# Second layer norm behind the dispatch: rows are scattered with their mean and inverse deviation

**Profile.** How to read it: one execution, slowest core, us unless ns; L and a number is a source line. 1 busy time by engine, 2 the same in 40 slices (tenths; PEclk the granted TensorE clock), 3 DMA queues, 4 the chain that set the end, 5 groups by cost and what they waited for, 6 DMA issues and landing times.

```text
span 547.9 us, 8416 instructions
## 1 busy us (share of the span) xinstructions
PE 488.1 (89%) x3123; PEld 411.9 (75%) x3123; DVE 400.3 (73%) x688; ACT 303.5 (55%) x588; POOL 220.4 (40%) x164
## 2 busy tenths in 40 slices
PE   2898988999999999999899706999999999999982
PEld 2666766888888888888687504889898989989772
DVE  6698689999888888862588631618786777878884
ACT  3566674454554455453477701938567595856610
POOL 4888118584444444334037750000414052140634
PEclk9999889999999999999899857999999999999977
DMA  8600029600000000000447866622447183553200
GB/s 220 143 2 1 0 87 317 203 1 1 0 1 1 1 0 2 1 0 1 174 121 167 202 147 203 148 78 77 119 138 204 51 262 75 179 154 115 77 18 15
DMA packets 43297, 50.75 MB, mean 93 GB/s; under 512 B 11433, under 2 KB 34968, under 8 KB 43256
## 3 DMA queue, kind: packets, MB, share of 16 engines
q1 hardware_dynamic: 30536, 40.60, 25.7%
q0 software_dynamic: 12144, 9.08, 7.3%
q10 hardware_dynamic: 576, 0.52, 0.4%
HBM read 29.79 MB, written 22.23 MB: 95 GB/s over the span
## 4 chain that ended last, share of the span: by engine, by line
PE 65%; DVE 11%; ACT 3%; issue 3%; DMA 2%; POOL 1%; POOLq 0%; DVEq 0%; ACTq 0%
PE PS L947 25%; PE PS L901 6%; PE PS L1129 5%; PE PS L1131 5%; PE PS L1130 5%; PE PS L1115 5%; PE PS L1117 5%; PE PS L1116 5%; DMA dispatched_rows<-XY,slot_i 2%; PE PS L1098 1%; ACT rT L746 1%; PE PS L981 1%; ACT XY L758 1%; POOL dispatched_rows L593 1%; DVE OHR L1299 1%
## 5 line engine op out<-in xcount | busy, mean ns | idle before, releaser
L947 PE MATMUL PS<-YS,A 125*125 125x512 f32 x625 | 160.4, 404 | 3.3 <-DVE XY L1341 1.9
L670 ACT ACTIVATE A<-PS 125x500 fp32r<-125x500 f32 (+1 forms) x175 | 90.3, 597 | 83.3 <-PE PS L901 83.2
L947 PEld LDWEIGHTS PS<-YS,A 125*125 125x125 f32 x625 | 112.1, 187 | 28.9 <-ACT A L670 3.8
L604 POOL DMA_INDIRECT out<-yb,tok_i x32 | 52.1, 1627 | 167.5 <-issue 90.8
L1544 DVE TENSOR_TENSOR hid_lo<-hid,hid_hi 128x492 fp32r<-128x492 f32 x64 | 42.6, 667 | 47.9 <-ACT hid_hi L801 47.8
L1129 PE MATMUL PS<-w_hi,hid_hi 128*123 128x256 f32 x256 | 74.5, 291 | 2.0 <-DVE hid_lo L1544 2.0
L796 ACT ACTIVATE hid<-PS,b1c 128x492 f32<-128x492 f32 x64 | 42.8, 670 | 57.0 <-PE PS L1117 48.1
L1131 PE MATMUL PS<-w_hi,hid_lo 128*123 128x256 f32 x256 | 73.1, 285 | 0.0
L1130 PE MATMUL PS<-w_lo,hid_hi 128*123 128x256 f32 x256 | 73.0, 285 | 0.0
L1299 DVE TENSOR_TENSOR OHV<-vT,lane_v 128x3150 bf16<-128x3150 bf16 x25 | 67.9, 2715 | 0.0
L556 POOL TENSOR_TENSOR acc<-acc,dev 125x512 f32<-125x512 f32 x23 | 32.0, 1392 | 78.2 <-ACT dev L707 78.1
(11 more groups left out here) (208 smaller groups left out, 845.7 us busy)
## 6 DMA issues: line engine op xcount, KB each, us to landing
raw<-in_L_ffn_w SPq DMA_DIRECT2D x16, 1024.0 KB, 7.1
dispatched_rows<-empty SPq DMA_DIRECT2D x8, 917.0 KB
tail<-dispatched_rows SPq DMA_DIRECT2D x8, 469.0 KB
R<-dispatched_rows SPq DMA_DIRECT2D x8, 448.0 KB
XY<-in_x SPq DMA_DIRECT2D x5, 560.0 KB
out<-XY SPq DMA_DIRECT2D x5, 448.0 KB
dispatched_rows<-empty SPq DMA_DIRECT2D x8, 90.1 KB
out<-yb,tok_i POOLq DMA_INDIRECT x32, 6.4
```

Of the source, the lines that this page charges most:

```text
L604: pool.indirect_dma_start(out=out, out_offset=bass.IndirectOffsetOnAxis(ap=tok_i[:, e % 2, j:j + 1], axis=0), in_=yb[:, e % 2, j, :], in_o ...
L670: act.activation(A[(t + 1) % 2][:, :, c[0] * CN:(c[0] + n) * CN].rearrange("p q (c w) -> p c q w", w=CN), PS[0:NP, count_bank(t, s), 0:n * ...
L947: mm = pe.matmul(o, A[(t + 1) % 2][:, q, :], YS[:, q].rearrange("p c d -> p (c d)"), start=(i == 0), stop=(i == NT - 1))
```

**Timings so far.**

| | us |
|---|---|
| time, median of 3 runs (lowest to highest) | 547.04 (546.15 to 547.49) |
| the profiled execution's own time / its span | 549.7 / 547.9 |
| TensorE busy | 488.1 (89%) |
| VectorE busy | 400.3 (73%) |
| ScalarE busy | 303.5 (55%) |
| GpSimd busy | 220.4 (40%) |

**Reference program.**

```python
x = x + gnn(layernorm(x), src, dst, ...)        # 3125 nodes x 256, 50000 edges, batch norm, relu
h = layernorm(x)                                # the second norm
logits = h @ gate_w + gate_b                    # 8 experts
probs = softmax(logits); idx = argmax(probs); prb = probs[idx]
pos = cumsum(one_hot(idx)) * one_hot(idx) - 1   # place in the expert's buffer
kept = pos < ceil(1.25 * T / 8)                 # 489 places
buf[idx, pos] = h                               # rows dispatched
y = relu(buf @ w1 + b1) @ w2 + b2               # 256 -> 1024 -> 256 for each expert
x = x + nan_to_num(y[idx, pos] * prb * kept)
```

**Modification.** A dispatched row is now 268 floats: token number, mean, inverse deviation, one empty field, eight logits and the residual row. ScalarE no longer normalises pairs; the un-normalised pair is turned, the gate weights have their column mean taken off beforehand, and VectorE multiplies the logits by the inverse deviation and adds the gate bias. VectorE normalises each expert's rows after they are loaded back. One load an expert, into one of three buffers, stands in place of two loads into one of two. The low halves of the first expert's weights wait for GpSimd's last issue. The filler products ahead of the first expert go from 14 to 9; those in the pair loop stay at two a pair. In the last expert the probabilities are formed ahead of the last results of the expert before.

```diff
-    TOK, LGT, RES = D, D + 4, D + 4 + NX
-    ROW = RES + D
+    ROW = D + 4 + NX + D
+    TOK, MEAN, RSTD, LGT, ROWX = 0, 1, 2, 4, 4 + NX
+    SENT = ROWX + D
...
+        sent = XY[:, :, ROW - SENT:ROW]
...
+            def load_rows(e):
+                rows_of = slots[bass.ds(e * SLOTS, SC), :].rearrange("(p j) c -> p j c", j=4)
                 for a, z in split(SP4, SSPLIT):
+                    sp.dma_start(G[a:z, e % 3], rows_of[a:z]).then_inc(r_ld[e % 3], 16)
...
             sp.wait_ge(scattered, 16 * NT)
-            for b in range(2):
-                load_rows(b, b)
+            load_rows(0)
             weights(1)
-            for b in range(2):
-                load_tail(b, b)
-            sp.wait_ge(out_init, 32 * len(ROUTES))
+            load_rows(1)
+            load_rows(2)
             for e in range(2, NX):
-                sp.wait_ge(r_turned, KD * (e - 1))
-                load_rows(e, e % 2)
                 weights(e)
-                sp.wait_ge(y_ready, 4 * (e - 1))
-                load_tail(e, e % 2)
+                if e + 1 < NX:
+                    sp.wait_ge(rows_normed, 4 * (e - 1))
+                    sp.wait_ge(y_ready, 4 * (e - 1))
+                    load_rows(e + 1)
...
                 pool.wait_ge(slots_ready, n + 1)
-                pool.wait_ge(h2_ready, t1)
...
-                        in_=XY[:, t, :], in_offset=None,
+                        in_=sent[:, t, :], in_offset=None,
                         bounds_check=NX * SLOTS - 1, oob_is_err=False).then_inc(scattered, 16)
+            pool.sem_inc(all_sent, 1)
...
-            def normalize(u):
-                act.wait_ge(nmr2_ready, u + 1)
-                for t in range(*PAIRS[u]):
-                    act.activation(Y[:, t, :], X[:, t, :], ACT.Identity, bias=nmr[:, t:t + 1],
-                                   scale=rstd[:, t:t + 1]).then_inc(h2_ready, 1)
...
+            pe.wait_ge(gate_ld, 32)
+            for k in range(KD):
+                pe.matmul(PS[:, R_BANK, D:D + NX], share[:], wg[:, k], start=(k == 0), stop=(k == KD - 1))
...
-                pe.wait_ge(h2_ready, t1)
+                pe.wait_ge(x2_ready, u + 1)
...
-                        mm = pe.transpose(PS[:, H2_BANK, c * NP:(c + 1) * NP], Y[:, t, k * 128:(k + 1) * 128], idn)
-                mm.then_inc(h2_turned, 1)
+                        mm = pe.transpose(PS[:, H2_BANK, c * NP:(c + 1) * NP], X[:, t, k * 128:(k + 1) * 128], idn)
+                mm.then_inc(xT_turned, 1)
...
             def turn_rows(e):
-                pe.wait_ge(r_ld[e % 2], 32 * (e // 2 + 1))
                 for k in range(KD):
                     for j in range(4):
-                        mm = pe.transpose(PS[:, k, j * SP4:(j + 1) * SP4], R[:, e % 2, j, k * 128:(k + 1) * 128],
+                        if k == 0:
+                            pe.wait_ge(rows_normed, 4 * e + j + 1)
+                        mm = pe.transpose(PS[:, k, j * SP4:(j + 1) * SP4], normed[:, j, k * 128:(k + 1) * 128],
                                           ident[0:SP4, 0:SP4])
...
-            keep_clock(H2_BANK, 14)
+            keep_clock(H2_BANK, 9)
...
-                link(dve.reciprocal(rstd[:, t0:t1], std[:, t0:t1]))
-                dve.scalar_tensor_tensor(out=nmr[:, t0:t1], in0=mv[:, t0:t1, 0], scalar=-1.0, in1=rstd[:, t0:t1],
-                                         op0=ALU.mult, op1=ALU.mult).then_inc(nmr2_ready, 1)
+                dve.reciprocal(sent[:, t0:t1, RSTD], std[:, t0:t1]).then_inc(rstd2_ready, 1)
...
+                link(dve.tensor_tensor(work, logit, wide(sent[:, t0:t1, RSTD]), ALU.mult))
+                link(dve.tensor_tensor(work, work, gate_row[:].to_broadcast([NP, t1 - t0, NX]), ALU.add))
...
+            dve.wait_ge(all_sent, 1)
             for half in range(2):
                 low_part(0, half)
...
+            def norm_rows(e, j0, j1):
+                dve.wait_ge(r_ld[e % 3], 32 * (e // 3 + 1))
+                if e >= 1:
+                    dve.wait_ge(r_turned, KD * e)
+                for j in range(j0, j1):
+                    dve.tensor_scalar(normed[:, j], G[:, e % 3, j, ROWX:], G[:, e % 3, j, MEAN:MEAN + 1],
+                                      G[:, e % 3, j, RSTD:RSTD + 1], ALU.subtract, ALU.mult).then_inc(rows_normed, 1)
...
+            NORM_AT = ((0, 1), (4, 5))
+            norm_rows(0, 0, 4)
             low_rows(0)
             for e in range(NX - 1):
                 for f in range(KF):
                     low_hidden(e, f)
+                    if f in NORM_AT[e == 0]:
+                        j = 2 * NORM_AT[e == 0].index(f)
+                        norm_rows(e + 1, j, j + 2)
...
+            probabilities(e)
+            tokens(e)
             for j in range(2, 4):
                 take_result(e - 1, j)
...
-            probabilities(e)
-            tokens(e)
             for j in range(4):
                 finish(e, j, j + 1)
```

More of the change, by code:

```diff
@@ L101, in gnn_then_moe @@
     keys = nc.dram_tensor("edge_keys", (E,), F32).ap()
-    slots = nc.dram_tensor("dispatched_rows", (NX * SLOTS, ROW), F32).ap()
+    slots = nc.dram_tensor("dispatched_rows", (NX * SLOTS, SENT), F32).ap()
     with ExitStack() as ctx:
@@ L138, in gnn_then_moe @@
         Y = XY[:, :, 0:D]
-        X = XY[:, :, RES:ROW]
+        X = XY[:, :, ROW - D:ROW]
+        sent = XY[:, :, ROW - SENT:ROW]
         Z = Part("z", "z").place("Z", [NP, NT, D])
@@ L172, in gnn_then_moe @@
         OHW = p.place("OHW", [128, CHUNKS, CN], BF16)
-        b2raw = p.place("b2raw", [LO_AT + NX, D + NX])
+        b2raw = p.place("b2raw", [LO_AT + NX, D])
         p = Part("a", "a")
@@ L224, in gnn_then_moe @@
         p = Part("z", "z")
-        R = p.place("R", [SP4, 2, 4, D])
-        tail = p.place("tail", [SP4, 2, 4, ROW - D])
+        G = p.place("G", [SP4, 3, 4, SENT])
+        normed = p.place("normed", [SP4, 4, D])
         yb = p.place("yb", [SP4, 2, 4, D])
@@ L229, in gnn_then_moe @@
         rT = p.place("rT", [128, 2, 2, KD, NP])
-        hT = p.place("hT", [128, 2, 2, KD, NP])
+        xT = p.place("xT", [128, 2, 2, KD, NP])
         def w1_of(a):
@@ L236, in w2_of @@
             return a[:, KD * F:].rearrange("p (k d) -> p k d", k=KF)
-        empty = sb("empty", [SP4, 1, ROW])
+        empty = sb("empty", [SP4, 1, SENT])
         ident = sb("ident", [128, 128])
@@ L258, in gnn_then_moe @@
         bn = sb("bn", [128, 8, KD])
-        b2x = sb("b2x", [LO_AT + NX, D + NX], F32R)
-        ones_r = sb("ones_r", [LO_AT + NX, NP], F32R)
+        b2x = sb("b2x", [LO_AT + NX, D], F32R)
+        share = sb("share", [128, 128])
+        gate_row = sb("gate_row", [NP, 1, NX])
         pick_b2 = sb("pick_b2", [LO_AT + NX, NX], F32R)
@@ L327, in gnn_then_moe @@
         out_init = sem("out_init")
-        var2_ready, std2_ready, nmr2_ready, h2_ready, h2_turned, h2T_ready, logits_done = (
-            sem(s) for s in ("var2_ready", "std2_ready", "nmr2_ready", "h2_ready", "h2_turned", "h2T_ready",
+        gate_centered, var2_ready, std2_ready, rstd2_ready, xT_turned, xT_ready, logits_done = (
+            sem(s) for s in ("gate_centered", "var2_ready", "std2_ready", "rstd2_ready", "xT_turned", "xT_ready",
                              "logits_done"))
@@ L334, in gnn_then_moe @@
         w_hi_ready, w_lo_ready = sem("w_hi_ready"), sem("w_lo_ready")
-        r_ld = [sem(f"r_ld{b}") for b in range(2)]
-        tail_ld = [sem(f"tail_ld{b}") for b in range(2)]
+        r_ld = [sem(f"r_ld{b}") for b in range(3)]
+        rows_normed = sem("rows_normed")
+        all_sent = sem("all_sent")
         r_turned, buf_hi_ready, buf_lo_ready, hid_done, hid_relu, hid_hi_ready, hid_lo_ready = (
@@ L416, in _ @@
             sp.dma_start(wg[:], gate_w.rearrange("(k p) e -> p k e", p=128)).then_inc(gate_ld, 16)
+            sp.dma_start(gate_row[:, 0], gate_b.rearrange("(a e) -> a e", a=1).to_broadcast([NP, NX])).then_inc(gate_ld, 16)
             sp.dma_start(b1r[0:NX * KF], b1.rearrange("e (f p) -> (e f) p", p=128)).then_inc(b1_ld, 16)
@@ L422, in _ @@
             for a in (0, LO_AT):
-                sp.dma_start(b2raw[a:a + NX, 0:D], b2).then_inc(b2_ld, 16)
-                sp.dma_start(b2raw[a:a + 1, D:], gate_b.rearrange("(a e) -> a e", a=1)).then_inc(b2_ld, 16)
+                sp.dma_start(b2raw[a:a + NX], b2).then_inc(b2_ld, 16)
             sp.wait_ge(consts, NCONST)
@@ L430, in _ @@
                 for a, z in split(SP4, SSPLIT):
-                    sp.dma_start(rows_of[a:z], empty[a:z].to_broadcast([z - a, 4, ROW])).then_inc(empties_stored, 16)
+                    sp.dma_start(rows_of[a:z], empty[a:z].to_broadcast([z - a, 4, SENT])).then_inc(empties_stored, 16)
             def weights(e, first=False):
@@ L440, in weights @@
                     sp.dma_start(place, source).then_inc(raw_ld[half], 16)
-            def load_rows(e, b):
-                rows_of = slots[bass.ds(e * SLOTS, SC), 0:D].rearrange("(p j) c -> p j c", j=4)
+            def load_rows(e):
```

(83 more changed lines are left out.)

**After the run.** The kernel now needs 2.6% more time.

The changed kernel takes 561.56 us (560.39 to 564.26, 4 runs) against 547.26 us before: slower, ratio 1.0255 with a 95% interval of 1.0213 to 1.0297. The profiled execution spans 560.8 us, 12.9 us more than before. The marks of the two traces show where that comes in.

A forecast was written before the change was run, and what follows sets the result against it. The prediction took the hand-over between the kernel's halves as the bound, TensorE idle until the last scattered row lands. Savings of 1.9 + 3.2 + 0.8 + 0.5 = 6.4 us from 547.0 gave 540.5 us, range 537.0 to 543.6.

The forecast's parts named there:

- undisturbed scatters: End of dispatch: low halves start only after all GpSimd scatters are issued, so two scatters no longer meet them; 1.94 us off.
- a shorter landing: Last scatter's issue to TensorE's release: with rows of 268 floats, 6.4 us instead of 9.56; 3.2 us off.
- fewer filler products: Ahead of the first expert: 9 fillers instead of 14 while the first rows are loaded and normalised; 0.8 us off.
- the tail: Last expert: ScalarE's first result (0.48 us) leaves the path because the probabilities come before; 0.5 us off.
- the strongest way to a slower kernel: Expert stage: VectorE's in-order norm waits for a late-released load, stalling TensorE 2.0 us in six experts; 552.6 us, slower 0.04.
- VectorE sets the pace of the loop over tile pairs; so no change there: Pair loop: VectorE loses one small operation a pair and gains two a group, so the time does not change.

**Why the prediction was wrong.**

The prediction added up 6.4 us of savings (undisturbed scatters 1.9, a shorter landing 3.2, fewer filler products 0.8, the tail 0.5) and put every other stage at no change. The kernel became 14.3 us slower. In the profiled executions the last scatter was taken up by GpSimd 7.35 us later and landed 5.98 us sooner after that; from there to the first expert's first product it took 0.79 us more, the first expert 1.84 us more, the third to the seventh expert 9.33 us more, and the tail 0.41 us less.

**The main cause: the next expert's rows are waited for in VectorE's queue.** The step that failed is that the sum put this wait at nothing. The prediction named it as the strongest way to a slower kernel and priced it at 2.0 us in each of six experts, but gave a slower kernel a chance of 0.04, without setting the time at which the load is released against the time at which VectorE needs it. In five experts VectorE, which works in order, stood 1.2 to 2.9 us (10.3 us in all) for rows whose load was released only when the results of the expert two back were finished. Low parts of the hidden layer came late, ScalarE waited for them and TensorE for ScalarE. The stretch from the second expert's results to the seventh's grew from 118.82 to 128.15 us. With a fourth row buffer, and VectorE's order as changed, the waits vanished, the stretch was 118.67 us and the kernel took 551.6 us instead of 561.6. So the mechanism and its size, 1.9 us in each of five experts, were as described, and their chance was not. SyncE's queue issues such a load in 0.75 us, but VectorE was let go 3.9 to 4.6 us after the issue began, and the issue began only 1.7 to 3.2 us ahead of the time at which VectorE would have used the rows. The prediction's own time for this case, 552.6 us, was still 9 us short, because it kept all the savings and no loss in the pair loop.

**"VectorE sets the pace of the loop over tile pairs; so no change there": wrong.** The balance of operations was counted, not the waits between engines. A group of two pairs takes 7.18 us at the full clock, 6.79 before. More costly was TensorE. It has one small product a group less (0.28 us) and no longer waits for ScalarE's normalised rows (0.36 us a group), so it comes earlier to the place where it needs VectorE's choice and stands there 1.50 us in one piece. Behind such a wait its granted clock fell to 0.50 between 297 and 298 us, and the next two groups took 10.17 and 9.04 us. The last scatter was taken up 7.35 us later instead of 1.94 us earlier. With filler products (products whose result nobody uses) in that idle time alone, the clock was 1.00 from 275 to 310 us, the groups in that stretch took 7.18 us, and the last scatter came 6.9 us sooner than in the changed kernel (555.2 us). The Trainium skill ("TensorE: Matmul & The Clock Gate", What's actually happening) says that the throttled state is the default and that activity releases it; the trace agrees as to a throttled level, 0.50, and a full one, 1.00. As to the release it does not, if activity is read as the profile's busy time: from 300 to 310 us the clock stayed at 0.50 while TensorE shows 5.00 us busy in each 5 us.

**"With the wait the low halves start only when all scatters are issued": wrong.** The bare semaphore increment was taken by GpSimd's queue while two scatters were still to be worked off. The low halves of the first expert's weights started at 326.32 us, the last scatter at 329.98; the two that were met took 2.88 and 1.90 us instead of 1.19, 2.4 us lost against 1.94 before. With a small memset behind the last scatter as the signal, the last three scatters took 1.19 to 1.20 us each. Nor did GpSimd set the pace at the end any more: ahead of its last three groups it waited 4.49, 3.37 and 1.18 us for VectorE's slot numbers, where before its last seven scatters (the prediction said eight) ran back to back. The Trainium skill ("SBUF — State Buffer", Who interferes with whom) says that a VectorE instruction with two SBUF inputs contends with a GpSimd instruction that reads SBUF; the low halves are of that form, and the trace agrees.

**The landing: right direction, too small.** The last scatter was expected to land 3.2 us sooner (9.56 to 6.4 us). It landed 3.58 us after its start, 6.0 us sooner. This is why the first expert started only 2.2 us late, although the last scatter was 7.35 us late. The 6.4 us were taken from the scatters of results, which were not a good stand-in.

**"0.8 us" from fewer fillers: wrong sign.** The nine products end after 3.98 us, but the load of the first rows lands only 4.3 us after the scatter's landing and the norm follows, so the rows are turned 4.66 us after TensorE's release, against 4.88 before. Turning and splitting them, at a granted clock of 0.50, then takes 2.96 us against 1.95. From TensorE's release to the first hidden product it is 7.6 us, 6.8 before. The first expert begins at the half clock (0.50 to about 345 us) and takes 13.57 us to its results against 11.73. In the kernel with all four mended, where 14 fillers stood there, it took 11.74 us. Fourteen fillers alone were not run.

**The tail: about right.** From the seventh expert's results to VectorE's last operation it is 45.6 us, 46.0 before; 0.5 us had been counted.

With all four losses mended (a fourth row buffer, the memset as signal, fillers where TensorE stands, and 14 fillers ahead of the first expert) the kernel takes 542.3 us, 1.3% less than before (ratio 0.9872, 0.9807 to 0.9937). That this is close to the 540.5 us predicted is partly luck, since the terms are others: the last scatter was taken up 0.55 us sooner than before, not 1.94; it landed 6.7 us sooner, not 3.2; and from TensorE's release to the first hidden product it took 0.7 us more, not 0.8 less. The change could save about what was predicted; new waits and the clock took more than that away.

**What to carry to other kernels.**

A wait that is put in the middle of an in-order engine's queue costs whatever hangs on the operations behind it: compare the time of release plus the whole landing with the time of first use, not the time that the queue takes to issue the load. When a change moves the places where TensorE waits, look at its idle time and granted clock before counting the gain. A signal that is to mean "this engine has finished" must come from an instruction of that engine, not from a bare increment in its queue.

**What the hardware showed that was not expected.**

- A bare semaphore increment behind GpSimd's last scatter released VectorE 3.66 us before that scatter was taken up (326.32 against 329.98 us).
- A wait of TensorE of 1.50 us in a group of 7.18 us was followed by a fall of the granted clock from 1.00 to 0.50 between 297 and 298 us; one that ended at 289.78 us was not. Fillers in these waits kept it at 1.00 up to 310 us in one kernel; in the kernel with all four mended it fell to 0.74 between 305 and 310 us in spite of them.
- The granted clock stayed at 0.50 from 300 to 310 us while TensorE shows as busy all the time (transposes, logits and two fillers a pair).
- Rows of 268 floats instead of 524 brought the median landing of a scatter from 9.3 to 4.0 us, more than in proportion. The DMA engines were also less busy meanwhile (a share of 0.31 to 0.49 from 300 to 310 us, 0.90 and 0.91 before); the two were not told apart.
- SyncE's queue issued the load of an expert's rows in 0.75 us, but VectorE was let go 3.9 to 4.6 us after the issue began. The next expert's weights are queued right behind it; whether they lengthen that was not tried.
